# Weights of a mixture of experts: loading and splitting them in the integer alignment stage, on ACT and GpSimd

## The chip, the cores and the metric

The kernel runs on one core of one Trainium2 chip. The metric is device time in microseconds (us). A core has a matrix engine (PE, with PEld for its weight loads), a vector engine (DVE), a scalar engine (ACT), GpSimd (POOL) and a sync engine (SP); each has a program of its own, runs it in order, and waits for the others on counting semaphores. DMAs are issued here by SP and by ACT, each through a queue of its own.

## The reference

Four layers, each an attention-like block and a feed-forward block with gates, on 16 blocks of 128 rows by 256 columns. The change touches the weights of the last feed-forward (a mixture of 8 experts, two of them chosen per row, and one shared expert), and puts work into the fourth block, an int8 product behind a time-warp alignment.

```python
def _L1_ffn_ref(x, weight_q, weight_scale, bias):        # the integer product
    amax = jnp.max(jnp.abs(x2d), axis=-1, keepdims=True)
    x_scale = jnp.maximum(amax, EPS) / 127.0
    x_q = jnp.clip(jnp.round(x2d / x_scale), -128, 127).astype(jnp.int8)
    acc = dot_general(x_q, weight_q)                     # int32
    return acc * x_scale * weight_scale[None, :] + bias

def _L3_ffn_ref(x, router, experts_gate, experts_up, experts_down, shared_gate, shared_up, shared_down):
    shared_out = (silu(x @ shared_gate) * (x @ shared_up)) @ shared_down
    router_probs = softmax(x @ router)
    topk_probs, topk_idx = top_k(router_probs, 2)
    coef = sum(one_hot(topk_idx, E) * topk_probs[..., None], axis=2)
    gate = einsum('th,ehd->etd', x_flat, experts_gate)
    up = einsum('th,ehd->etd', x_flat, experts_up)
    expert_out = einsum('etd,edh->eth', silu(gate) * up, experts_down)
    return einsum('eth,te->th', expert_out, coef) + shared_out

x = x + tanh(g_xattn[1]) * _L1_xattn_ref(ctx_1024, layernorm(x))
x = x + tanh(g_ffn[1]) * _L1_ffn_ref(layernorm(x), ...)
...
x = x + tanh(g_ffn[3]) * _L3_ffn_ref(layernorm(x), ...)
```

## The kernel before, in words

The program is a row of stages: retention, switch attention, distances, warp, alignment with the int8 product (`stage_align_int8`), relative attention L2, low-rank feed-forward, attention L3, mixture (`stage_mixture_ffn`). Between two stages all engines meet, and GpSimd clears the semaphores; at a stage's start GpSimd raises each of the new ones by 16 (`prime`, L178), which is why most waits are for `after(n)`, that is n + 16. In every stage a loop runs over the 16 blocks, and each engine's order of work in it is written out by hand.

*The alignment stage* handles one block per step. PE multiplies the warp path by the context (L1259, into PSUM); DVE adds x to it (L1218), takes statistics (L198, L201); GpSimd makes rstd, the inverse root of the variance, with two tiny operations (`inverse_root`: L205, L207). Meanwhile DVE finishes the block before: L1225, then L1227 (PSUM times a weight-scale tile), L1229 (two SBUF tiles added), L1232 (the result). Then it normalizes the new block (L213, which waits for rstd) and quantizes it (L1236 to L1246). GpSimd runs nothing else in the loop, a `Fori` over 16 blocks (L1201). ACT computes nothing here: it issues the DMAs of weights of later stages (L1206), in the order low-rank (6 DMAs), L3 attention (8), mixture (9). SP issues the loads of x, context and path, two blocks ahead (L1174 to L1176), the stage's own weights, and the stores.

*The mixture weights* are float32 tiles, 128 partitions each: gate and up (1.05 MB each), shared gate and shared up (0.26 MB each), down with the shared down (1.31 MB), and a router of 8 KB; 3.94 MB in all. The low-rank weights are 0.66 MB, partly in rows of 256 bytes, those of L3 attention 1.31 MB. Products in the mixture stage use a split weight: hi, the weight rounded to the type fp32r, and lo, the weight less hi (`split_product`, L87 to L93). The split is made at the start of the mixture stage, ahead of its loop: ACT rounds gate, up and the shared ones in six operations (L2195) and DVE subtracts (L2159); DVE rounds down in five (L2156) and GpSimd subtracts (L2070). PE waits for all of it (L2243 to L2245). DVE's program then waits for the DMA of a table, `iota_in` (L2160), which SP issues third, behind x of blocks 0 and 1 (L2050 to L2052), and only then comes the statistic of block 0.

Of the kernel before, what the change touches and what calls it, by code (L numbers as in the profile page):

```python
# [7 lines left out]
ALU = mybir.AluOpType  # L8
ACT = mybir.ActivationFunctionType
AX = mybir.AxisListType  # L10
F32 = mybir.dt.float32
F32R = mybir.dt.float32r
# [5 lines left out]
B = 16  # L18
S = 128
D = 256  # L20
DT = D // 128
# [49 lines left out]
def after(n):  # L71


    return n + PRIME
# [71 lines left out]
class Kernel:  # L146


    def __init__(self, nc, ins, out):
        self.nc, self.ins, self.out = nc, ins, out  # L150
        self.unprimed, self.used = [], []
# [310 lines left out]
E = 8  # L462
# [675 lines left out]
                    pe.transpose(t_ps[:, 0:128], entry[:, :], k.ident[:, :]).then_inc(entry_T, 1)  # L1138


def stage_align_int8(k, x_in, path, x_out, later_weights):

    nc = k.nc
    ROUND = 1.5 * 2.0 ** 23
# [1 line left out]
    with ExitStack() as ctx:  # L1146
        sb = lambda n, s, t=F32: ctx.enter_context(nc.sbuf_tensor("int8_" + n, s, t))
        ps = lambda n, s, t=F32: ctx.enter_context(nc.psum_tensor("int8_" + n, s, t))
        sem = lambda n: k.semaphore(ctx, "int8_" + n)
        x = [sb(f"x{u}", [128, D]) for u in range(2)]  # L1150
        c = [sb(f"c{u}", [128, D]) for u in range(2)]
        p = [sb(f"p{u}", [128, S]) for u in range(2)]
# [16 lines left out]
        with nc.Block() as block:  # L1169
# [25 lines left out]
            @block.gpsimd  # L1195
            def _(pool):
                k.prime(pool)
                pool.tensor_copy(identb[:, :], k.ident[:, :]).then_inc(weights_cast, 1)
                pool.wait_ge(weights_in, after(48))
                pool.tensor_copy(w[:, :, :], w8[:, :, :].bitcast(I8)).then_inc(weights_cast, 1)  # L1200
                with pool.Fori(0, B) as b:  # L1201
                    ln.inverse_root(pool, b)

            @block.scalar
            def _(act):
                for w_later in later_weights:  # L1206
                    w_later.load(act)

            @block.vector
            def _(dve):  # L1210
# [753 lines left out]
HE = 128  # L1964


NT = E + 2


class MixtureWeights:  # L1970

    LOADED = 16 * 9

    def __init__(self, k, ctx):
        sb = lambda n, s: ctx.enter_context(k.nc.sbuf_tensor("mix_" + n, s, F32))
        self.ins = k.ins
        self.loaded = k.nc.alloc_semaphore("mix_weights_loaded")
        self.router = sb("w_router", [128, DT, E])
        self.gate, self.up = sb("w_gate", [128, DT, E, HE]), sb("w_up", [128, DT, E, HE])
        self.sgate, self.sup = sb("w_sgate", [128, DT, D]), sb("w_sup", [128, DT, D])  # L1980
        self.down = sb("w_down", [128, NT, D])

    def load(self, engine):
        w = lambda n: self.ins["L3_ffn_" + n]
# [11 lines left out]
def stage_mixture_ffn(k, x_in, x_out, weights):  # L1996
# [5 lines left out]
    with ExitStack() as ctx:  # L2002
# [2 lines left out]
        sem = lambda n: k.semaphore(ctx, "mix_" + n)  # L2005
        x = [sb(f"x{u}", [128, D]) for u in range(2)]
        xo = [sb(f"xo{u}", [128, D]) for u in range(2)]
        w_router, w_gate, w_up, w_down = weights.router, weights.gate, weights.up, weights.down
        w_sgate, w_sup = weights.sgate, weights.sup
        iota_j, base_e = sb("iota_j", [128, S]), sb("base_e", [128, E])  # L2010
        ln = LayerNorm(k, ctx, "mix_ln")
        xnT = sb("xnT", [128, DT, S])
        xnT_hi, xnT_lo = sb("xnT_hi", [128, DT, S], F32R), sb("xnT_lo", [128, DT, S], F32R)
        parts = lambda n, s: (sb(f"w_{n}_hi", s, F32R), sb(f"w_{n}_lo", s, F32R))
        gate_parts, up_parts = parts("gate", [128, DT, E, HE]), parts("up", [128, DT, E, HE])
        sgate_parts, sup_parts = parts("sgate", [128, DT, D]), parts("sup", [128, DT, D])
        down_parts = parts("down", [128, NT, D])
        z, top, top_i, top_f = sb("z", [128, E]), sb("top", [128, 8]), sb("top_i", [128, 8], mybir.dt.uint32), sb("top_f", [128, 8])
        zs, ez, total, rtotal = sb("zs", [128, E]), sb("ez", [128, E]), sb("total", [128, 1]), sb("rtotal", [128, 1])
        first, both, coef = sb("first", [128, E]), sb("both", [128, E]), sb("coef", [128, E])  # L2020
# [10 lines left out]
        consts, xT_ps, xT_ready, xT_lo_ready, logits, rstep, zs_ready, ez_ready, gu_done, act_ready, hid_ready = map(sem, (  # L2031
            "consts", "xT_ps", "xT_ready", "xT_lo_ready", "logits", "rstep", "zs_ready", "ez_ready", "gu_done", "act_ready", "hid_ready"))
        hT_ps, hT_hi_ready, hT_lo_ready, out_done, xo_ready = map(sem, ("hT_ps", "hT_hi_ready", "hT_lo_ready", "out_done", "xo_ready"))
        w_hi, w_lo, down_hi, down_lo = map(sem, ("w_hi", "w_lo", "down_hi", "down_lo"))

        four = lambda w, j: w[:, :, 4 * j:4 * j + 4, :]
        split = [(four(w, j), (four(p[0], j), four(p[1], j))) for j in range(2) for w, p in ((w_gate, gate_parts), (w_up, up_parts))]
        split += [(w[:, :, :], (p[0][:, :, :], p[1][:, :, :])) for w, p in ((w_sgate, sgate_parts), (w_sup, sup_parts))]
        with nc.Block() as block:

            @block.sync
# [21 lines left out]
            @block.gpsimd  # L2063
            def _(pool):
                k.prime(pool)
                pool.memset(base_e[:, :], math.e).then_inc(consts, 1)
                pool.wait_ge(consts, after(1))
                for c in range(0, NT, 2):
                    pool.wait_ge(down_hi, after(c // 2 + 1))
                    pool.tensor_tensor(down_parts[1][:, c:c + 2, :], w_down[:, c:c + 2, :], down_parts[0][:, c:c + 2, :].bitcast(F32),  # L2070
                                       ALU.subtract).then_inc(down_lo, 1)
                with pool.Fori(0, B) as b:
                    ln.inverse_root(pool, b)
                    pool.wait_ge(xT_ready, after(b + 1))
                    pool.wait_ge(gu_done, after(b * 3))
                    pool.tensor_tensor(xnT_lo[:, :, :], xnT[:, :, :], xnT_hi[:, :, :].bitcast(F32), ALU.subtract).then_inc(xT_lo_ready, 1)

                    pool.wait_ge(zs_ready, after(b + 1))
                    pool.wait_ge(rstep, after(b * RSTEPS))
                    pool.tensor_tensor(ez[:, :], base_e[:, :], zs[:, :], ALU.pow).then_inc(ez_ready, 1)  # L2080

            @block.vector
            def _(dve):
# [67 lines left out]
                    dve.scalar_tensor_tensor(xo[u][:, :], o_ps[:, 0:D], k.gates[:, 7:8], x[u][:, :],  # L2151
                                             ALU.mult, ALU.add).then_inc(xo_ready, 1)

                for j in range(5):
                    dve.wait_ge(weights.loaded, weights.LOADED)
                    dve.tensor_copy(down_parts[0][:, 2 * j:2 * j + 2, :], w_down[:, 2 * j:2 * j + 2, :]).then_inc(down_hi, 1)  # L2156
                for n, (w, (hi, lo)) in enumerate(split):
                    dve.wait_ge(w_hi, after(n + 1))
                    dve.tensor_tensor(lo, w, hi.bitcast(F32), ALU.subtract).then_inc(w_lo, 1)  # L2159
                dve.wait_ge(iota_in, after(16))  # L2160
                in_two_phases(dve, step)

            @block.scalar
            def _(act):
                def step(b, u, front=True, main=True):
                    if main:

                        act.wait_ge(table_in, after(b))
                        act.activation(table_pull[:, :], k.eps[:, :], ACT.Silu).then_inc(table_in, 1)
                        for j in range(3):  # L2170
                            act.wait_ge(gu_done, after(b * 3 + (j + 1)))
                            act.wait_ge(hid_ready, after(b * 3))
                            n = 512 if j < 2 else D
                            act.activation(act_g[:, 512 * j:512 * j + n], g_ps[j][:, 0:n], ACT.Silu).then_inc(act_ready, 1)  # L2174
                    def copy_hidden(j):
                        n = 4 if j < 2 else 2
                        act.wait_ge(hT_ps, after(b * 3 + (j + 1)))
                        act.wait_ge(out_done, after(b))
                        act.activation(hT_hi[:, 4 * j:4 * j + n, :], g_ps[j][:, 0:n * S].rearrange("p (m s) -> p m s", s=S),
                                       ACT.Copy).then_inc(hT_hi_ready, 1)  # L2180

                    if main:
                        copy_hidden(0)
                        copy_hidden(1)
                    if front:
                        act.wait_ge(xT_ps, after(b + 2))
                        act.wait_ge(gu_done, after(b * 3 + 3))
                        act.activation(xnT_hi[:, :, :], t_ps[:, 0:D].rearrange("p (t s) -> p t s", s=S), ACT.Copy)
                        act.activation(xnT[:, :, :], t_ps[:, 0:D].rearrange("p (t s) -> p t s", s=S), ACT.Copy).then_inc(xT_ready, 1)  # L2189
                    if main:  # L2190
                        copy_hidden(2)

                act.wait_ge(weights.loaded, weights.LOADED)
                for w, (hi, lo) in split:
                    act.activation(hi, w, ACT.Copy).then_inc(w_hi, 1)  # L2195
                in_two_phases(act, step)

            @block.tensor
            def _(pe):
# [41 lines left out]
                        last.then_inc(out_done, 1)  # L2241

                pe.wait_ge(weights.loaded, weights.LOADED)  # L2243
                pe.wait_ge(w_lo, after(len(split)))
                pe.wait_ge(down_lo, after(NT // 2))  # L2245
                in_two_phases(pe, step)


# [3 lines left out]
def build(nc, ins, out):  # L2252
    k = Kernel(nc, ins, out)
    with ExitStack() as ctx:
# [48 lines left out]
        stage_warp(k, dist, costs, steps, path)  # L2303
        k.clear_semaphores()
        L3_weights = AttentionWeights(k, ctx, "L3", False)
        low_rank_weights, mixture_weights = LowRankWeights(k, ctx), MixtureWeights(k, ctx)
        stage_align_int8(k, x_in, path, x, (low_rank_weights, L3_weights, mixture_weights))
        k.clear_semaphores()
        x, x_in = x_after(4), x
        bounce = [scratch(f"bounce{u}", ((S * (S + 1)) * H,)) for u in range(2)]  # L2310
# [43 lines left out]
```

## Time and profile before

| | us |
|---|---|
| median of three runs | 2166.54 |
| lowest and highest | 2166.14, 2167.79 |
| profiled execution: its span, first to last instruction | 2165.0 |
| PE busy in the span | 1479.0 (68%) |
| DVE busy in the span | 1407.6 (65%) |
| ACT busy in the span | 633.9 (29%) |
| GpSimd (POOL) busy in the span | 339.8 (16%) |

The page has the span of the profiled execution and no other time of it; the span is 1.54 us below the median of the runs. Times in the rows are microseconds from the span's start. The stages have different limits, so a stage's rows are read by themselves: what DVE or PE waits for there, and what stands next in its program.

### The profile page before, as it was taken

The page shows a single profiled execution, that of the slowest core. Times are in us where ns is not written, and L with a number is a line of the kernel's source. Part 1 is how long each engine was busy: PE and PEld are TensorE (multiplying, and loading weights), DVE is VectorE, ACT ScalarE, POOL GpSimd, SP SyncE. Part 2 cuts the span into 40 slices and gives each one's busy share as a digit, 9 for nine tenths or more (in the row PEclk, how much of TensorE's full clock was granted, in tenths as well). Part 3 has the DMA queues.
Part 4 walks back from the last instruction along what each step waited for, and adds up shares of the span by engine and source line. Part 5 has one row for each costly group of instructions (what it writes and reads, how often), then busy time and mean ns, then how long its engine had stood idle before and what let it go on. Part 6 is the DMA issues. An engine that isn't in the chain of part 4 may idle for free. (4 is left out here: it accounts for less than half of the span.)

```text
span 2165.0 us, 32942 instructions
## 1 busy us (share of the span) xinstructions
PE 1479.0 (68%) x9593; PEld 1171.9 (54%) x9593; DVE 1407.6 (65%) x3515; ACT 633.9 (29%) x2082; POOL 339.8 (16%) x472
## 2 busy tenths in 40 slices
PE   4769999999999760000234667667497777659998
PEld 2348888888888650000013445445286555538887
DVE  5866666666666476947574877877543777765555
ACT  2322121212121130000001655555343555443332
POOL 4740000000000010000011322322210010122221
PEclk9669999999999855555555666666598788869999
DMA  5530000000000141041622232232122111000000
GB/s 179 182 91 6 10 5 6 9 5 10 5 10 6 49 121 25 0 78 20 179 78 80 103 139 103 104 136 99 62 65 62 33 31 34 27 16 18 19 19 18
DMA packets 109582, 121.13 MB, mean 56 GB/s; under 512 B 13506, under 2 KB 101395, under 8 KB 105044
## 3 DMA queue, kind: packets, MB, share of 16 engines
q1 hardware_dynamic: 92048, 102.70, 15.4%
q10 hardware_dynamic: 17476, 17.75, 2.9%
q8 instruction: 25, 0.41, 0.1%
q14 instruction: 33, 0.27, 0.0%
HBM read 84.62 MB, written 35.80 MB: 56 GB/s over the span
## 5 line engine op out<-in xcount | busy, mean ns | idle before, releaser
L1770 PE MATMUL L_r_ps<-ident,L_prob 128*128 128x128 f32 x512 | 114.7, 382 | 138.6 <-ACT L_rel L1665 52.6
L698 DVE TENSOR_TENSOR moa_oe<-moa_y_ps,moa_ogT 128x1024 fp32r<-128x1024 f32 x128 | 155.3, 1223 | 76.6 <-PE moa_y_ps L765 74.8
L1770 PEld LDWEIGHTS L_r_ps<-ident,L_prob 128*128 128x128 f32 x512 | 81.3, 193 | 177.4 <-ACT L_rel L1665 63.4
L91 PE MATMUL moa_k_ps<-moa_w_out_hi,moa_oe 128*128 128x256 f32 x512 | 155.6, 304 | 11.9 <-DVE moa_oe L698 11.9
L1138 PE MATMUL warp_t_ps<-ident,warp_entry 128*128 128x128 f32 x1 | 0.5, 473 | 221.6 <-DVE warpb_hit L1121 221.6
L93 PE MATMUL moa_k_ps<-moa_w_out_hi,moa_oe 128*128 128x256 f32 x512 | 143.8, 281 | 0.0
L92 PE MATMUL moa_k_ps<-moa_w_out_lo,moa_oe 128*128 128x256 f32 x512 | 143.6, 280 | 0.0
L1644 ACT ACTIVATE L_xnT<-L_a_ps 128x256 f32<-128x256 f32 x32 | 12.3, 384 | 428.7 <-PE L_a_ps L1712 428.7
L1449 POOL TENSOR_TENSOR L_att<-L_masked,L_mask_add 128x512 f32<-128x512 f32 x64 | 86.7, 1364 | 227.3 <-DVE L_masked L1546 227.3
L1138 PEld LDWEIGHTS warp_t_ps<-ident,warp_entry 128*128 128x128 f32 x1 | 0.2, 183 | 221.9 <-DVE warpb_hit L1121 221.9
L91 PEld LDWEIGHTS moa_k_ps<-moa_w_out_hi,moa_oe 128*128 128x128 f32 x512 | 96.9, 189 | 24.7 <-issue 14.8
L1632 ACT ACTIVATE L_prob<-L_att,L_nmax 128x128 f32<-128x128 f32 x256 | 98.2, 389 | 34.9 <-DVE L_nmax L1552 34.9
L665 DVE COPY_PREDICATED moa_v_sel<-moa_onehot,moa_y_ps 128x512 f32<-128x512 int32 x112 | 82.3, 735 | 35.6 <-DVE moa_v_sel L665 29.4
L91 PE MATMUL moa_y_ps<-moa_w_value_hi,moa_xnT_hi 128*128 128x512 f32 x256 | 102.1, 399 | 0.0
L92 PE MATMUL moa_y_ps<-moa_w_value_lo,moa_xnT_hi 128*128 128x512 f32 x256 | 100.6, 393 | 0.0
L93 PE MATMUL moa_y_ps<-moa_w_value_hi,moa_xnT_lo 128*128 128x512 f32 x256 | 99.7, 389 | 0.0
L1509 DVE TENSOR_TENSOR L_prob<-L_prob,L_rtotal 128x512 f32<-128x512 f32 x128 | 96.3, 753 | 4.4
L92 PEld LDWEIGHTS moa_k_ps<-moa_w_out_lo,moa_oe 128*128 128x128 f32 x512 | 97.5, 190 | 0.0
L93 PEld LDWEIGHTS moa_k_ps<-moa_w_out_hi,moa_oe 128*128 128x128 f32 x512 | 97.0, 189 | 0.0
L1632 ACT ACTIVATE L_prob<-L_s_ps,L_smax 128x128 f32<-128x128 f32 x256 | 90.2, 383 | 0.6 <-PE L_r_ps L1770 0.4
L1757 PE MATMUL L_s_ps<-L_kz,L_qT 32*128 32x256 f32 x512 | 80.1, 498 | 13.6 <-DVE L_kz L1479 9.3
L715 ACT ACTIVATE moa_v_sel<-moa_y_ps 128x512 f32<-128x512 f32 x16 | 9.6, 598 | 262.4 <-PE moa_y_ps L93 262.4
(323 smaller groups left out, 4159.4 us busy)
## 6 DMA issues: line engine op xcount, KB each, us to landing
bounce<-L_rel SPq DMA_DIRECT2D x16, 1032.0 KB, 3.9
L_shifted<-bounce SPq DMA_DIRECT2D x16, 1024.0 KB, 4.8
ret_staged_values<-in_w_value_dram ACTq DMA_DIRECT2D x8, 512.0 KB, 3.8
ret_staged_outputs<-in_w_out_dram ACTq DMA_DIRECT2D x8, 512.0 KB, 3.9
ret_cT<-in_ctxT_pairs_dram SPq DMA_DIRECT2D x16, 256.0 KB, 2.9
L_x<-x_after SPq DMA_DIRECT2D x32, 128.0 KB, 2.1
L_cT<-in_ctxT_pairs_dram SPq DMA_DIRECT2D x32, 128.0 KB, 2.1
L_res<-x_after SPq DMA_DIRECT2D x32, 128.0 KB, 2.1
```

The lines of the kernel that those rows point to most:

```text
L91: pe.matmul(out, x_hi, w_hi, start=first, stop=False)
L92: pe.matmul(out, x_hi, w_lo, start=False, stop=False)
L93: return pe.matmul(out, x_lo, w_hi, start=False, stop=last)
L665: dve.copy_predicated(v_sel[:, :, :], onehot[:, e, :].bitcast(I32).unsqueeze(2).to_broadcast([128, MH, MD]), y_ps[e % 2][:, :, :].rearrang ...
L698: dve.tensor_tensor(oe[e % 2][:, :, :, :].rearrange("p a m s -> p a (m s)"), y_ps[e % 2][:, :, :].rearrange("p m s -> p (m s)").unsqueeze( ...
L715: act.activation(v_sel[:, :, :], y_ps[0][:, :, :].rearrange("p m (h k) -> p (m h) k", k=MD), ACT.Copy).then_inc(y_taken, 1)
L1449: pool.tensor_tensor(att[:, heads, :], masked[:, heads, :], mask_add[:, :].unsqueeze(1).to_broadcast([128, 4, S]), ALU.add).then_inc(added, 1)
L1509: dve.tensor_tensor(prob[:, heads, :], prob[:, heads, :], rtotal[:, heads].unsqueeze(2).to_broadcast([128, 4, S]), ALU.mult).then_inc(norm ...
L1632: last = act.activation(prob[:, h, :], source(h), ACT.Exp, bias=bias[:, h:h + 1], scale=scale, accum_out=total[:, h:h + 1])
L1644: act.activation(xnT[:, :, :], a_ps[:, 0:D].rearrange("p (t s) -> p t s", s=S), ACT.Copy).then_inc(xT_ready, 1)
L1757: last = pe.matmul(s_ps[r][:, 2 * half:2 * half + 2, :], qT[rows, half, :], kz[rows, half, :, :], start=True, stop=True, tile_position=(32 ...
L1770: last = pe.transpose(r_ps[g % 2][:, j, :], prob[:, 4 * g + j, :], k.ident[:, :])
```

## The change

The mixture object now owns the split tiles, for the rest of the program. The raw weights lie in a staging area that is given back behind the alignment stage. In that stage ACT issues the mixture's nine DMAs first, ahead of those of the low-rank stage and of L3 attention; then it waits for all nine and rounds the weights in 15 pieces of 128x512 (gate 4, up 4, shared gate, shared up, down 5). GpSimd's loop is written out, and behind the inverse root of block b it subtracts piece b, which waits for the rounding of piece b. From the mixture stage all splitting is taken out, with four semaphores; PE waits for the counter of the 15 subtractions instead.

```diff
-def stage_align_int8(k, x_in, path, x_out, later_weights):
+def stage_align_int8(k, x_in, path, x_out, later_weights, mixture):
...
-                with pool.Fori(0, B) as b:
+                for b in range(B):
                     ln.inverse_root(pool, b)
+                    if b < len(mixture.pieces):
+                        mixture.split_piece(pool, b)
 
             @block.scalar
             def _(act):
                 for w_later in later_weights:
                     w_later.load(act)
+                act.wait_ge(mixture.loaded, mixture.LOADED)
+                for n in range(len(mixture.pieces)):
+                    mixture.round_piece(act, n)
...
-    def __init__(self, k, ctx):
+    def __init__(self, k, ctx, staging):
...
+        self.gate_parts, self.up_parts = parts("gate", [128, DT, E, HE]), parts("up", [128, DT, E, HE])
...
+        self.gate, self.up = raw("w_gate", [128, DT, E, HE]), raw("w_up", [128, DT, E, HE])
...
+        self.pieces = []
+        for w, parts_of in ((self.gate, self.gate_parts), (self.up, self.up_parts)):
+            for t in range(DT):
+                for e in range(0, E, 4):
+                    self.pieces.append([a[:, t, e:e + 4, :] for a in (w, *parts_of)])
+        for w, parts_of in ((self.sgate, self.sgate_parts), (self.sup, self.sup_parts)):
+            self.pieces.append([a[:, :, :] for a in (w, *parts_of)])
+        for c in range(0, NT, 2):
+            self.pieces.append([a[:, c:c + 2, :] for a in (self.down, *self.down_parts)])
+
+    def round_piece(self, act, n):
+        w, hi, lo = self.pieces[n]
+        act.activation(hi, w, ACT.Copy).then_inc(self.rounded, 1)
+
+    def split_piece(self, pool, n):
+        w, hi, lo = self.pieces[n]
+        pool.wait_ge(self.rounded, n + 1)
+        pool.tensor_tensor(lo, w, hi.bitcast(F32), ALU.subtract).then_inc(self.split, 1)
...
-                for c in range(0, NT, 2):
-                    pool.wait_ge(down_hi, after(c // 2 + 1))
-                    pool.tensor_tensor(down_parts[1][:, c:c + 2, :], w_down[:, c:c + 2, :], down_parts[0][:, c:c + 2, :].bitcast(F32),
-                                       ALU.subtract).then_inc(down_lo, 1)
...
-                for j in range(5):
-                    dve.wait_ge(weights.loaded, weights.LOADED)
-                    dve.tensor_copy(down_parts[0][:, 2 * j:2 * j + 2, :], w_down[:, 2 * j:2 * j + 2, :]).then_inc(down_hi, 1)
-                for n, (w, (hi, lo)) in enumerate(split):
-                    dve.wait_ge(w_hi, after(n + 1))
-                    dve.tensor_tensor(lo, w, hi.bitcast(F32), ALU.subtract).then_inc(w_lo, 1)
                 dve.wait_ge(iota_in, after(16))
...
-                act.wait_ge(weights.loaded, weights.LOADED)
-                for w, (hi, lo) in split:
-                    act.activation(hi, w, ACT.Copy).then_inc(w_hi, 1)
...
                 pe.wait_ge(weights.loaded, weights.LOADED)
-                pe.wait_ge(w_lo, after(len(split)))
-                pe.wait_ge(down_lo, after(NT // 2))
+                pe.wait_ge(weights.split, len(weights.pieces))
...
-        low_rank_weights, mixture_weights = LowRankWeights(k, ctx), MixtureWeights(k, ctx)
-        stage_align_int8(k, x_in, path, x, (low_rank_weights, L3_weights, mixture_weights))
+        low_rank_weights = LowRankWeights(k, ctx)
+        with ExitStack() as staging:
+            mixture_weights = MixtureWeights(k, ctx, staging)
+            stage_align_int8(k, x_in, path, x, (mixture_weights, low_rank_weights, L3_weights), mixture_weights)
```

## Rows read from the trace of the kernel before

**Rows 1.** The page: the span.
```profile
span 2165.0 us, 32942 instructions
```

**Rows 2.** Timeline, mixture stage's opening (start us, duration, engine, what [idle before <-releaser]).
```profile
1926.53 0.42 SPq L2052 DMA_DIRECT2D mix_iota_j<-in_c_iota_dram  x1
...
1927.79 1.23 DVE L2159 TENSOR_TENSOR mix_w_gate_lo<-mix_w_gate,mix_w_gate_hi 128x1024 fp32r<-128x1024 f32 x1 [0.32 <-POOLq L178]
...
1928.93 2.30 DVE L2159 TENSOR_TENSOR mix_w_up_lo<-mix_w_up,mix_w_up_hi 128x1024 fp32r<-128x1024 f32 x1
...
1938.89 0.41 DVE L198 BATCH_NORM_STATS2 mix_ln_stats<-mix_x 128x6 f32<-128x256 f32 x1
...
1941.21 0.66 PE L2225 MATMUL mix_t_ps<-ident,mix_ln_xn 128*128 128x128 f32 x2 [19.13 <-DVE mix_ln_xn L213]
```

**Rows 3.** The chain that ended last, same place (start, duration, what).
```profile
1937.30 1.67 DVE mix_w_sup_lo L2159
```

**Rows 4.** Windows, whole alignment stage: busy PE, PEld, DVE, ACT, POOL, clock, DMA.
```profile
1046.50:1153.80 107.30, 33.54 (x96) 12.42 (x96) 70.76 (x224) 0.00 (x0) 12.74 (x34) 0.50 0.44 127
```

**Rows 5.** Timeline of the alignment stage's loop, block 4.
```profile
1079.62 0.55 POOL L207 TENSOR_TENSOR int_ln_rstd<-int_ln_ve,minus_half 128x1 f32<-128x1 f32 x1
...
1080.24 0.48 DVE L1227 SCALAR_TENSOR_TENSOR int_scaled<-int_a_ps,int_scale,int_w_scale 128x256 f32<-128x256 f32 x1 [0.78 <-PE int_a_ps L1272]
1080.76 0.42 DVE L1229 TENSOR_TENSOR int_biased<-int_scaled,int_bias 128x256 f32<-128x256 f32 x1
```

**Rows 6.** Waits of DVE, 1075 to 1150.7 (total us, times, longest us).
```profile
DVE int_xa L1218 <- issue: 2.0, 5, 0.4
```

**Rows 7.** Tile mix_iota_j: time of its DMA from issue to landing.
```profile
DMA to landing us min/median/max: 1.9/1.9/1.9
```

**Rows 8.** Timeline, start of the L3 attention stage.
```profile
1663.31 0.66 PE L1712 MATMUL L_a_ps<-ident,L_ln_xn 128*128 128x128 f32 x2 [8.10 <-DVE L_gbo L1519]
```

**Rows 9.** Line L2195, 128x512 (xcount: ns min/median/max, first and last start).
```profile
L2195 ACT ACTIVATE mix_w_sgate_hi<-mix_w_sgate x1: 613/613/613, 1929.5 to 1929.5; 128x512 fp32r<-128x512 f32 x1
```

**Rows 10.** Timeline, alignment stage's start; last, landing times of tile mix_w_down.
```profile
1062.83 0.41 DVE L213 TENSOR_SCALAR int_ln_xn<-int_xa,int_ln_mv,int_ln_rstd 128x256 f32<-128x256 f32 x1
...
1064.88 0.48 DVE L1218 SCALAR_TENSOR_TENSOR int_xa<-int_e_ps,gates,int_x 128x256 f32<-128x256 f32 x1
...
1065.80 1.63 ACTq L1993 DMA_DIRECT2D mix_w_down<-n_L_ffn_shared_down_dram  x1
...
1072.36 0.48 DVE L1218 SCALAR_TENSOR_TENSOR int_xa<-int_e_ps,gates,int_x 128x256 f32<-128x256 f32 x1 [1.77 <-PE int_e_ps L1259]
...
DMA to landing us min/median/max: 8.1/9.0/9.9
```

**Rows 11.** DMA view, 1047 to 1056, then 1064 to 1075 (q1, SP's: packets, MB).
```profile
DMA packets 3437, 2.19 MB, mean 244 GB/s; under 512 B 1765, under 2 KB 3372, under 8 KB 3437
...
DMA packets 4589, 3.56 MB, mean 324 GB/s; under 512 B 220, under 2 KB 4587, under 8 KB 4587
...
q1 hardware_dynamic: 1133, 0.91, 26.0%
```

**Rows 12.** Timeline of the retention stage, GpSimd beside DVE.
```profile
64.16 2.47 DVE L356 TENSOR_TENSOR ret_sc<-ret_sc_ps,ret_decay 128x512 f32<-128x512 f32 x4
...
64.80 2.35 POOL L329 TENSOR_TENSOR moa_w_out_lo<-ret_staged_outputs,moa_w_out_hi 128x1024 f32 x1
...
69.99 1.27 POOL L320 TENSOR_TENSOR ret_k_parts<-ret_cT,ret_k_rot 128x512 f32<-128x512 f32 x1
70.13 1.28 DVE L213 TENSOR_SCALAR ret_ln_xn<-ret_x,ret_ln_mv,ret_ln_rstd 128x256 f32<-128x256 f32 x1 [1.01 <-POOL ret_ln_rstd L207]
```

**Rows 13.** Timeline of L2 attention; last, line L1546 (ns min/median/max, first and last start).
```profile
1192.63 1.27 POOL L1449 TENSOR_TENSOR L_att<-L_masked,L_mask_add 128x512 f32<-128x512 f32 x1 [0.62 <-DVE L_masked L1546]
...
1193.07 1.38 DVE L1546 TENSOR_TENSOR L_masked<-L_att,L_mask_s 128x512 f32<-128x512 f32 x1
...
L1546 DVE TENSOR_TENSOR L_masked<-L_att,L_mask_s x64: 676/692/1384, 1188.4 to 1542.6; 128x512 f32<-128x512 f32 x64
```

More of the change, by code:

```diff
@@ L1972 @@
     LOADED = 16 * 9
-    def __init__(self, k, ctx):
-        sb = lambda n, s: ctx.enter_context(k.nc.sbuf_tensor("mix_" + n, s, F32))
+    def __init__(self, k, ctx, staging):
+        sb = lambda n, s, t=F32: ctx.enter_context(k.nc.sbuf_tensor("mix_" + n, s, t))
+        raw = lambda n, s: staging.enter_context(k.nc.sbuf_tensor("mix_" + n, s, F32))
+        parts = lambda n, s: (sb(f"w_{n}_hi", s, F32R), sb(f"w_{n}_lo", s, F32R))
         self.ins = k.ins
         self.loaded = k.nc.alloc_semaphore("mix_weights_loaded")
+        self.rounded, self.split = k.nc.alloc_semaphore("mix_weights_rounded"), k.nc.alloc_semaphore("mix_weights_split")
         self.router = sb("w_router", [128, DT, E])
-        self.gate, self.up = sb("w_gate", [128, DT, E, HE]), sb("w_up", [128, DT, E, HE])
-        self.sgate, self.sup = sb("w_sgate", [128, DT, D]), sb("w_sup", [128, DT, D])
-        self.down = sb("w_down", [128, NT, D])
+        self.gate_parts, self.up_parts = parts("gate", [128, DT, E, HE]), parts("up", [128, DT, E, HE])
+        self.sgate_parts, self.sup_parts = parts("sgate", [128, DT, D]), parts("sup", [128, DT, D])
+        self.down_parts = parts("down", [128, NT, D])
+        self.gate, self.up = raw("w_gate", [128, DT, E, HE]), raw("w_up", [128, DT, E, HE])
+        self.sgate, self.sup = raw("w_sgate", [128, DT, D]), raw("w_sup", [128, DT, D])
+        self.down = raw("w_down", [128, NT, D])
+        self.pieces = []
[14 more added lines that the diff above has]
+        pool.tensor_tensor(lo, w, hi.bitcast(F32), ALU.subtract).then_inc(self.split, 1)
     def load(self, engine):
@@ L2007, in stage_mixture_ffn @@
         xo = [sb(f"xo{u}", [128, D]) for u in range(2)]
-        w_router, w_gate, w_up, w_down = weights.router, weights.gate, weights.up, weights.down
-        w_sgate, w_sup = weights.sgate, weights.sup
+        w_router = weights.router
+        gate_parts, up_parts, down_parts = weights.gate_parts, weights.up_parts, weights.down_parts
+        sgate_parts, sup_parts = weights.sgate_parts, weights.sup_parts
         iota_j, base_e = sb("iota_j", [128, S]), sb("base_e", [128, E])
@@ L2013, in stage_mixture_ffn @@
         xnT_hi, xnT_lo = sb("xnT_hi", [128, DT, S], F32R), sb("xnT_lo", [128, DT, S], F32R)
[L2014 to L2017, printed above, removed]
         z, top, top_i, top_f = sb("z", [128, E]), sb("top", [128, 8]), sb("top_i", [128, 8], mybir.dt.uint32), sb("top_f", [128, 8])
@@ L2033, in stage_mixture_ffn @@
         hT_ps, hT_hi_ready, hT_lo_ready, out_done, xo_ready = map(sem, ("hT_ps", "hT_hi_ready", "hT_lo_ready", "out_done", "xo_ready"))
[L2034 to L2038, printed above, removed]
         with nc.Block() as block:
```

## The prediction

> **What bounds the kernel now.** The page comes first [rows 1]: one core, a span of 2165.0 us. The kernel is a row of stages with a barrier between them, so shares of the whole span say little; each stage has its own limit. The change touches two stages, so I read the timeline of each, then the waits, then the DMA view.
>
> The opening of the mixture stage [rows 2]: until 1938.89 DVE does nothing but weights, five casts and six subtractions. Only then comes the statistic of block 0 (L198), and PE gets its first transpose at 1941.21. The chain that ended last runs through these subtractions [rows 3], so a microsecond off them is one off the kernel. Their price is inflated: the same 128x1024 subtraction takes 1.23 us alone and 2.30 us once GpSimd's subtractions run beside it [rows 2].
>
> The alignment stage (1046.5 to 1153.8) looks empty: ACT is busy 0.00 us in it and GpSimd 12.74 of 107.3 [rows 4]. But its loop is a DVE chain. In an iteration of some 5.9 us DVE waits 0.78 us for PE ahead of L1227 [rows 5]; behind L1229 its only wait of any size is the loop branch, 2.0 us in five times [rows 6]. What delays L1229 therefore delays the stage in full.
>
> **What it removes.** From the mixture stage: DVE's casts and subtractions, ACT's six roundings and GpSimd's five subtractions (which run beside DVE's). The gain is DVE's: L198 of block 0 starts when its inputs are there. DVE's program then waits first for iota_in, the third DMA of SP's queue, behind both x: issued at 1926.53, landed 1.9 us later [rows 2, 7], so 1928.45. With some 0.05 us for the semaphore L198 starts at 1928.5 instead of 1938.89: **gain 10.4 us**. GpSimd's priming is over by then (it released L2159 at 1927.79, with one of its last semaphores [rows 2]), and PE's waits for the weights are long satisfied: iota is what is late next. PE's cold start stays: it idled 19 us before its first transposes and will have idled about 8, but after 8.10 us idle at the start of L3 attention two transposes take 0.66 us, just as the two at 1941.21 [rows 2, 8].
>
> **What it adds to the alignment stage.** Fifteen roundings of 128x512 on ACT, 0.61 us each by the row of the shared gate [rows 9]; ACT is empty there, so only the first can be on the path. Fifteen subtractions of 128x512 on GpSimd, 1.27 us each by undisturbed two-input operations of that size [rows 12, 13]. Each stands in GpSimd's program behind the inverse root of the same number. That makes two costs.
>
> *First, the wait.* Subtraction 0 waits for rounding 0, and that for all nine mixture DMAs. Behind it on GpSimd stands the inverse root of block 1, and for its rstd waits DVE's L213, which in the trace runs from 1062.83 to 1063.24 [rows 10]. When do the nine DMAs land? Before, they were last in ACT's queue and the last landed at 1065.80 + 9.9 = 1075.7 [rows 10]. Now 1.97 MB (low-rank 0.66, L3 attention 1.31, by the tiles' shapes) go behind them, and with it some 8/11 of the 0.91 MB that SP's queue moved from 1064 to 1075: 2.63 MB at the 324 GB/s of that stretch are 8.1 us [rows 11]: 1067.6. Half of the packets of the first stretch, which passed at 244 GB/s only, were under 512 bytes, and those of the low-rank weights are among the loads that go behind; at 244 GB/s it would be 10.8 us and 1064.9. I take **Tm = 1067**. The late bound: 3.94 MB and SP's 1.4 MB at 244 GB/s from 1047 on, 1068.9, plus a landing lag of about 1: 1070.
>
> From Tm: wake-up 0.1, rounding 0.61, subtraction 1.27, L205 0.19, L207 0.55 and 0.16 between them: rstd at Tm + 2.9. Now subtraction 1 goes ahead of L213 on what GpSimd and DVE share. The retention stage shows it in the same order: GpSimd's 128x512 operation starts at 69.99, behind its rstd, and L213 is recorded at 1.28 us instead of 0.41 and ends 0.15 us after it [rows 10, 12]. So L213 of block 1 ends at Tm + 2.9 + 1.25 + 0.15 = 1071.3, against 1063.24: 8.1 us. Part of it was lost anyway: block 3 waited for its path DMA, and L1218 came at 1072.36, 7.48 us after the one before instead of 5.75 [rows 10]. With everything later that load is in time: 1.7 us come back. **Cost 6.4 us.** Delays of the stage's own first loads hide in this wait.
>
> *Second, the port, in every later iteration.* In block 4 the subtraction would start with rstd's end, at 1080.14, and end at 1081.41 [rows 5]. L1227 reads PSUM and one SBUF tile; retention's L356 with such inputs stays at 0.62 us apiece beside GpSimd [rows 12]. L1229 reads two SBUF tiles, as L1546 does: that grew from 0.69 to 1.38 us beside L1449 and ended 0.55 us after it, so 0.14 us of its start-up overlapped [rows 13]. L1229 then ends at 1081.41 + 0.42 - 0.14 = 1081.69 instead of 1081.18: 0.5 us. Thirteen iterations (subtractions 2 to 14): **cost 6.5 us**. Bounds: nothing, if the operations slip past each other, and 13 times 1.0, if each subtraction starts just ahead of a DVE operation. I take 0.5, since the rows give both start times.
>
> The rule, weighed: the Trainium skill, page "SBUF — State Buffer", section "Who interferes with whom", says that a DVE instruction with two SBUF inputs has its second input through the read port of GpSimd, and that the later of the two is blocked until the first has finished whole. It speaks against this change. The row shows the block, less 0.14 us of overlap; by the rule to the letter each iteration would lose 0.64 us and the sum would be 1.8 us higher.
>
> *What is moved.* The six low-rank and eight L3 loads go behind the mixture's nine in ACT's queue. L2 attention runs until past 1542.6 [rows 13], the low-rank stage follows, and L3's first transpose is at 1663.31 [rows 8]; all landed by 1076 before, and the same bytes land by then again. That is a cover of over 460 us; without it PE would stand until they land. No DMA moves on SP's or GpSimd's queue. GpSimd's loop becomes straight code: 0, because GpSimd is idle for most of an iteration [rows 4]; a bound either way is a branch's 0.4 us an iteration [rows 6].
>
> **The sum**, on the profiled execution: 2165.0 - 10.4 + 6.4 + 6.5 = 2167.5. The median of the three runs is 1.54 above that span, so 2169.0: 2.5 us slower, 0.1%, which a measurement can hardly tell from no change (0.2%, or 4.3 us, is about what it can).
>
> **The rivals.**
> (a) No port cost: L1229 isn't held up. For it: the starts on GpSimd are rough in the trace. Against: [rows 12, 13]. 2169.0 - 6.5 = 2162.5.
> (b) It does what it is meant to do: both costs vanish, with the weights landed by 1061. Against: 3.94 MB in 13 us would need the whole of some 300 GB/s. 2166.54 - 10.4 = 2156.1.
> (c) The weights land late, on the slower side. Each microsecond past 1067 is one on the kernel; from Tm = 1068.9 it is slower by over 0.2%, and at 1070 it gives 2172.0. For it: the first stretch ran at 244 GB/s [rows 11].
> (d) Each subtraction takes a whole hold of the port: GpSimd starts some 0.5 us later than I place it and meets L1229 at its start. 13 by 1.0 instead of 6.5: 2175.5. Against: in [rows 12] it starts with rstd's end.
>
> **How the numbers follow.** Forecast 0.60 (by itself 2165.5 to 2172: Tm within 1.5 us, the port at 0.35 to 0.64); (a) 0.12; (b) 0.06; (c) 0.14; (d) 0.08. Faster by over 0.2% means below 2162.2: (b) and half of (a), 0.12. Slower means above 2170.9: most of (c), (d) and the forecast's upper edge, 0.28. Within 0.2%: 0.60. The range leaves out (b) and the far part of (d): 2161.8 to 2174.0.
>
> **What would show it.** L198 of block 0 of the mixture stage about 2 us after the iota DMA's issue (the gain); subtraction 0 some 0.8 us after the last mixture landing, and L213 of block 1 recorded at about 1.28 us (the wait); L1229 near 0.93 us instead of 0.42 in thirteen blocks (the port); iterations of 6.2 to 6.5 us. L1229 still at 0.42 makes me wrong by (a); a first subtraction before 1061 by (b), after 1070 by (c); iterations above 6.8 us by (d).

## The result, and the profile after

The changed kernel takes 2172.78 us (median of 6 runs, 2171.98 to 2175.34); the kernel before, 2166.34 (2164.36 to 2171.08). The ratio is 1.0027, 95% interval 1.0015 to 1.0038: slower by about 0.3%, some 6 us, where 2.5 us were forecast. The time lies in the range of the prediction, but one term of its sum, the wait, was some 3 us too small.

The span of the profiled execution, from the page (before: [rows 1]):

```profile
span 2170.2 us, 32896 instructions
```

To see where 5.2 us of span came from, I cut both spans at the first DMA that SP issues in each stage. In the changed kernel's timeline, SP alone (start us, duration, engine, what), these rows are:

```profile
1048.64 0.34 SPq L1174 DMA_DIRECT2D int_x<-x_after  x1
...
1171.89 0.83 SPq L1395 DMA_DIRECT2D L_x<-x_after  x2
...
1577.76 0.81 SPq L1849 DMA_DIRECT2D lr_x<-x_after  x2
...
1676.25 0.81 SPq L1395 DMA_DIRECT2D L_x<-x_after  x2
...
1940.41 0.81 SPq L2066 DMA_DIRECT2D mix_x<-x_after  x2
```

The same five in the kernel before:

```profile
1046.50 0.34 SPq L1174 DMA_DIRECT2D int_x<-x_after  x1
...
1153.79 0.83 SPq L1390 DMA_DIRECT2D L_x<-x_after  x2
...
1560.67 0.94 SPq L1844 DMA_DIRECT2D lr_x<-x_after  x2
...
1658.38 0.81 SPq L1390 DMA_DIRECT2D L_x<-x_after  x2
...
1925.66 0.82 SPq L2044 DMA_DIRECT2D mix_x<-x_after  x2
```

The stages' lengths (differences taken before rounding):

| stage | before, us | after, us | difference |
|---|---|---|---|
| all up to the alignment stage | 1046.5 | 1048.6 | +2.1 |
| integer alignment | 107.3 | 123.3 | +16.0 |
| L2 attention | 406.9 | 405.9 | -1.0 |
| low rank | 97.7 | 98.5 | +0.8 |
| L3 attention | 267.3 | 264.2 | -3.1 |
| mixture of experts | 239.3 | 229.8 | -9.6 |
| span | 2165.0 | 2170.2 | +5.2 |

So the mixture stage gave nearly what was expected, and the alignment stage took more. (Only the second and the last stage hold changed code; for the others see the end of the part on the prediction.)

**The mixture stage's opening** (timeline; [rows 2] answer to it):

```profile
1941.28 0.42 SPq L2074 DMA_DIRECT2D mix_iota_j<-in_c_iota_dram  x1
1942.54 0.11 POOL L2088 MEMSET mix_base_e<- 128x8 f32 x1 [22.39 <-issue]
1943.31 0.43 DVE L198 BATCH_NORM_STATS2 mix_ln_stats<-mix_x 128x6 f32<-128x256 f32 x1 [5.81 <-DMA mix_iota_j<-in_c_iota_dram]
...
1945.63 0.66 PE L2234 MATMUL mix_t_ps<-ident,mix_ln_xn 128*128 128x128 f32 x2 [8.66 <-DVE mix_ln_xn L213]
```

DVE's weight work is gone, and the statistic of block 0 starts 2.90 us after the stage's first DMA issue, where it was 13.23 (1938.89 - 1925.66): 10.3 us. The bracket names iota's DMA as what came last. PE's first two transposes take 0.66 us, as before.

**The alignment stage's start** (timeline, ACT's DMA issues, GpSimd and the first operations of the split):

```profile
1059.18 2.24 ACTq L2022 DMA_DIRECT2D mix_w_down<-n_L_ffn_shared_down_dram  x1
1061.45 0.69 ACTq L1814 DMA_DIRECT2D lr_u<-in_L_ffn_U_dram  x1
1062.17 1.64 ACTq L1815 DMA_DIRECT2D lr_u<-in_L_ffn_U_dram  x1
1063.85 2.90 ACTq L1816 DMA_DIRECT2D lr_v<-in_L_ffn_V_dram  x1
...
1072.03 0.45 ACTq L1323 DMA_DIRECT2D L_bo<-in_L_xattn_bo_dram  x1
1072.53 2.19 ACT L2005 ACTIVATE mix_w_gate_hi<-mix_w_gate 128x512 fp32r<-128x512 f32 x4 [254.07 <-issue]
1073.23 1.27 POOL L2010 TENSOR_TENSOR mix_w_gate_lo<-mix_w_gate,mix_w_gate_hi 128x512 fp32r<-128x512 f32 x1 [14.24 <-ACT mix_w_gate_hi L2005]
...
1075.25 1.27 POOL L2010 TENSOR_TENSOR mix_w_gate_lo<-mix_w_gate,mix_w_gate_hi 128x512 fp32r<-128x512 f32 x1
1075.32 1.35 DVE L213 TENSOR_SCALAR int_ln_xn<-int_xa,int_ln_mv,int_ln_rstd 128x256 f32<-128x256 f32 x1 [9.59 <-POOL int_ln_rstd L207]
```

The last landing of the mixture's weights, from the tile view of mix_w_down:

```profile
DMA to landing us min/median/max: 8.8/9.1/9.5
```

1059.18 + 9.5 = 1068.7 at the latest; but the first rounding starts at 1072.53. The idle time ahead of it ends in "issue", not in "DMA": ACT was not waiting for the weights. Its last DMA issue, that of L3's bias L_bo, ended at 1072.03 + 0.45 = 1072.48, and the rounding followed 0.05 us later. Fourteen issues of the low-rank and L3 loads stand between the last mixture load and the first rounding in ACT's own program.

**The loop** (timeline, two neighbouring blocks; [rows 5] answer to it; below, line L1234 in the tile view of int_biased: count, ns min/median/max, first and last start):

```profile
1080.34 1.27 POOL L2010 TENSOR_TENSOR mix_w_gate_lo<-mix_w_gate,mix_w_gate_hi 128x512 fp32r<-128x512 f32 x1
1080.44 0.48 DVE L1232 SCALAR_TENSOR_TENSOR int_scaled<-int_a_ps,int_scale,int_w_scale 128x256 f32<-128x256 f32 x1 [0.78 <-PE int_a_ps L1277]
1080.96 0.93 DVE L1234 TENSOR_TENSOR int_biased<-int_scaled,int_bias 128x256 f32<-128x256 f32 x1
...
1084.97 0.48 DVE L1223 SCALAR_TENSOR_TENSOR int_xa<-int_e_ps,gates,int_x 128x256 f32<-128x256 f32 x1 [0.43 <-issue]
1087.00 1.26 POOL L2010 TENSOR_TENSOR mix_w_gate_lo<-mix_w_gate,mix_w_gate_hi 128x512 fp32r<-128x512 f32 x1
...
1087.71 0.83 DVE L1234 TENSOR_TENSOR int_biased<-int_scaled,int_bias 128x256 f32<-128x256 f32 x1
...
1097.71 0.48 DVE L1223 SCALAR_TENSOR_TENSOR int_xa<-int_e_ps,gates,int_x 128x256 f32<-128x256 f32 x1 [0.40 <-issue]
```

```profile
L1234 DVE TENSOR_TENSOR int_biased<-int_scaled,int_bias x16: 424/840/928, 1064.7 to 1168.3; 128x256 f32<-128x256 f32 x16
```

The addition of the bias (L1229 before, L1234 now) grew from 0.42 to 0.83 or 0.93 us, by turns, and ends 0.28 us after the subtraction beside it (1088.54 against 1088.26). Two iterations take 12.74 us (1084.97 to 1097.71), where two took 11.82 before: 0.46 us an iteration. In the timeline of the kernel before:

```profile
1078.11 0.48 DVE L1218 SCALAR_TENSOR_TENSOR int_xa<-int_e_ps,gates,int_x 128x256 f32<-128x256 f32 x1
...
1084.18 0.48 DVE L1218 SCALAR_TENSOR_TENSOR int_xa<-int_e_ps,gates,int_x 128x256 f32<-128x256 f32 x1 [0.40 <-issue]
...
1089.93 0.48 DVE L1218 SCALAR_TENSOR_TENSOR int_xa<-int_e_ps,gates,int_x 128x256 f32<-128x256 f32 x1
```

### The profile page after: what moved, and what is told of

Its sections match the earlier page's. It is cut to its first block and busy times, and to the rows that moved or that the text cites. A ratio compares the mean times of both kernels' runs of the same rounds, so it can differ in the third digit from the quotient of the medians.

```text
span 2170.2 us, 32896 instructions
## 1 busy us (share of the span) xinstructions
PE 1474.7 (68%) x9593; PEld 1168.3 (54%) x9593; DVE 1402.2 (65%) x3504; ACT 636.0 (29%) x2091; POOL 347.5 (16%) x482
## 5 line engine op out<-in xcount | busy, mean ns | idle before, releaser
L2151 DVE SCALAR_TENSOR_TENSOR mix_hid<-mix_act_g,mix_coef,mix_u_ps 128x128 f32<-128x128 f32 x128 | 36.0, 344 | 63.6 <-ACT mix_act_g L2186 63.6
```

The lines of the kernel that those rows point to most:

```text
L2151: last = dve.scalar_tensor_tensor(hid[:, cols], act_g[:, cols], coef[:, 4 * j + e:4 * j + e + 1], u_ps[j][:, e * HE:e * HE + HE], ALU.mult ...
```

## The experiments

**The theory.** The loss in the alignment stage, 16.0 us, is two things. One is a wait at the start: GpSimd's first subtraction waits for ACT's first rounding, ACT gets to it only behind fourteen DMA issues, and GpSimd's inverse root of block 1, with all of DVE's chain, stands behind that. The other is a cost in every iteration: DVE's two-input addition is held up while GpSimd's subtraction reads. Rivals: the order of the loads or GpSimd's written-out loop costs something; the delay is the weights' landing alone; any work on GpSimd holds DVE up. Each kernel is compared below by its time and by the length of its alignment stage, cut as above.

| kernel | time (median), us | ratio to before, 95% interval | alignment, us |
|---|---|---|---|
| before (three series) | 2165.8 to 2166.3 | 1 | 107.3 |
| after | 2172.78 | 1.0027 (1.0015 to 1.0038) | 123.3 |
| e1_act_first | 2169.76 | 1.0017 (1.0008 to 1.0026) | 121.0 |
| e2_late | 2163.62 | 0.9992 (0.9983 to 1.0001) | 115.0 |
| e3_slot | 2164.79 | 0.9995 (0.9986 to 1.0004) | 116.1 |
| e4_late_slot | 2155.61 | 0.9957 (0.9943 to 0.9970) | 107.1 |
| e5_order_unrolled | 2167.95 | 1.0001 (0.9992 to 1.0010) | 107.3 |
| e6_write_only | 2166.10 | 0.9999 (0.9990 to 1.0008) | 117.4 |
| e7_iota_second | 2155.14 | 0.9942 (0.9928 to 0.9956) | 107.8 |

**Rounding ahead of the other loads (e1_act_first).** ACT issues the mixture's nine DMAs, waits, rounds, and only then issues the low-rank and L3 loads.

```diff
-                for w_later in later_weights:
-                    w_later.load(act)
+                mixture.load(act)
                 act.wait_ge(mixture.loaded, mixture.LOADED)
                 for n in range(len(mixture.pieces)):
                     mixture.round_piece(act, n)
+                for w_later in later_weights:
+                    if w_later is not mixture:
+                        w_later.load(act)
```

> The changed kernel, but ACT issues only the mixture's nine DMAs, waits for them, does the fifteen roundings, and issues the other 14 DMAs behind that. Theory W: the stall of GpSimd ends where ACT gets to its first rounding, and that was held up by the issue of 14 more DMAs: in the changed kernel's profile the last mixture load landed about 20.0 us after the stage's first DMA issue and the first rounding began 23.9 us after it. Here the rounding starts about 20.1 us after it, 3.8 us come back: 2169.0 us. Rival: what counts is the landing, and ACT's issue is hidden or is paid elsewhere: 2172.8 us, no change.

Measured: 2169.76 us. In the timeline the idle time ahead of ACT's first rounding now ends in the DMA:

```profile
1060.03 3.11 ACTq L2024 DMA_DIRECT2D mix_w_down<-n_L_ffn_shared_down_dram  x1
...
1069.25 2.19 ACT L2007 ACTIVATE mix_w_gate_hi<-mix_w_gate 128x512 fp32r<-128x512 f32 x4 [252.20 <-DMA mix_w_down<-n_L_ffn_shared_down_dram]
1069.96 1.27 POOL L2012 TENSOR_TENSOR mix_w_gate_lo<-mix_w_gate,mix_w_gate_hi 128x512 fp32r<-128x512 f32 x1 [9.85 <-ACT mix_w_gate_hi L2007]
1070.95 0.38 ACTq L1816 DMA_DIRECT2D lr_u<-in_L_ffn_U_dram  x1
...
1076.54 0.61 ACT L2007 ACTIVATE mix_w_down_hi<-mix_w_down 128x512 fp32r<-128x512 f32 x1
```

GpSimd waits 9.85 us instead of 14.24, and the rounding starts 21.7 us after the stage's first DMA issue (1047.57), not 23.9. That the issues held ACT up is so shown. The gain, 2.2 us of stage, is smaller than the hold of some 3.8 us (1068.7 to 1072.5) would let one think, because in this execution the weights themselves landed later: the last of their issues came 12.5 us after the stage's first one, against 10.5 in the changed kernel. The times alone would not settle it, since the intervals of the two ratios overlap; the rows do. The last two rows show something else: the first of the fourteen issues, which now stand behind all fifteen roundings in ACT's program, came at 1070.95, and the last rounding started only at 1076.54. The issues ran beside the roundings ahead of them.

**The split three blocks later (e2_late).** GpSimd takes piece n behind the inverse root of block n+3, with two pieces each in the last two blocks.

```diff
-                    if b < len(mixture.pieces):
-                        mixture.split_piece(pool, b)
+                    for n in {14: (11, 12), 15: (13, 14)}.get(b, (b - 3,) if b >= 3 else ()):
+                        mixture.split_piece(pool, n)
```

> The changed kernel, but GpSimd subtracts piece 0 behind the inverse root of block 3, piece 1 behind that of block 4 and so on, and two pieces behind each of blocks 14 and 15. Theory W: the wait for the rounding is gone from the path (9.6 us), the port cost stays, at 0.46 us an iteration, with some 1 us more where two pieces stand together: about 2164 us; GpSimd does not wait for ACT in the profile. Rival: the cost of the stage is that of loading 3.94 MB first, or of GpSimd's straight code; then moving the pieces gains little: 2170 to 2173 us.

Measured: 2163.62 us. The rounding is as late as in the changed kernel, and nobody waits for it: of L213 (tile view of int_ln_xn) none is longer than 0.41 us any more, while the addition of the bias stays slow.

```profile
L213 DVE TENSOR_SCALAR int_ln_xn<-int_xa,int_ln_mv,int_ln_rstd x16: 400/406/412, 1058.2 to 1154.9; 128x256 f32<-128x256 f32 x16
...
L1234 DVE TENSOR_TENSOR int_biased<-int_scaled,int_bias x16: 424/842/989, 1063.7 to 1158.9; 128x256 f32<-128x256 f32 x16
```

The stage is 8.3 us shorter than after the change: that much was saved by taking the wait away. What is left over the stage before, 7.7 us, is the cost by iteration, which is larger where two pieces stand together: there L1237, the next operation with two SBUF inputs, is held up too (1.27 and 1.37 us instead of 0.48).

**The split in a gap of DVE's chain (e3_slot).** Before each subtraction GpSimd waits for the last quantizing step of the block; the DVE operations that follow (L1223, L198, L201 of the changed kernel) read one tile in SBUF, the first of them beside one in PSUM.

```diff
                     if b < len(mixture.pieces):
+                        pool.wait_ge(step_done, after(b * 5 + 5))
                         mixture.split_piece(pool, b)
```

> The changed kernel, but GpSimd waits for DVE's last quantizing step of block b (L1251 of the changed kernel) before it subtracts piece b, so that the 1.27 us lie where DVE works on one SBUF input or on PSUM. Theory W: L1234 is back at 0.42 us in every block, L213 of block 1 at 0.41, iterations at 5.75 and 6.07 us; the wait for the rounding stays: 2172.8 - 6.1 - 0.9 = 2165.8 us. Rival: L1234 isn't slowed by the subtraction as such (GpSimd's time per iteration is what counts): iterations stay at 6.16 and 6.57 us, 2172 us.

Measured: 2164.79 us. The additions are back at their old length; the wait at the start is nearly the same (a row of the tile view, then one of the timeline).

```profile
L1235 DVE TENSOR_TENSOR int_biased<-int_scaled,int_bias x16: 424/425/426, 1065.3 to 1161.7; 128x256 f32<-128x256 f32 x16
...
1073.51 1.27 POOL L2011 TENSOR_TENSOR mix_w_gate_lo<-mix_w_gate,mix_w_gate_hi 128x512 fp32r<-128x512 f32 x1 [13.72 <-ACT mix_w_gate_hi L2006]
```

The stage is 7.2 us shorter than after the change: 13 x 0.46 = 6.0, and 0.9 of the one L213 that took 1.35 us. What is left over the stage before, 8.8 us, is the wait alone.

**Both (e4_late_slot).**

```diff
-                    if b < len(mixture.pieces):
-                        mixture.split_piece(pool, b)
+                    if b >= 3:
+                        pool.wait_ge(step_done, after(b * 5 + 5))
+                    for n in {14: (11, 12), 15: (13, 14)}.get(b, (b - 3,) if b >= 3 else ()):
+                        mixture.split_piece(pool, n)
```

> Both: pieces from block 3 on, two each at blocks 14 and 15, and each behind DVE's last quantizing step of its block. Theory W: both costs are gone and the gain in the mixture stage stays: 2172.8 - 9.6 - 6.1 = 2157 us, 9.3 us below the kernel before. Rival: something else in the change costs the alignment stage (order of the loads, straight code, tiles that live longer): it stays above 2160 us.

Measured: 2155.61 us, 0.9957 of the kernel before. The alignment stage is 107.1 us long, as if nothing had been put in it, though GpSimd does all of the splitting there (windows view over the stage: busy PE, PEld, DVE, ACT, POOL, clock, DMA; [rows 4] answer to it):

```profile
1047.25:1154.38 107.13, 33.50 (x96) 12.37 (x96) 71.18 (x224) 7.90 (x15) 31.31 (x49) 0.50 0.43 127
```

The two savings add up: 8.3 + 7.2 = 15.5, and together they give 16.1 us. So the two causes account for the whole loss of the stage, and this version beats both kernels.

**The side effects alone (e5_order_unrolled).** The kernel before, with the new order of loads and GpSimd's loop written out.

```diff
-                with pool.Fori(0, B) as b:
+                for b in range(B):
...
-        stage_align_int8(k, x_in, path, x, (low_rank_weights, L3_weights, mixture_weights))
+        stage_align_int8(k, x_in, path, x, (mixture_weights, low_rank_weights, L3_weights))
```

> The kernel before with two side effects of the change alone: the mixture's nine loads first in ACT's order of DMA issues, and GpSimd's alignment loop written out as straight code. No splitting is moved. My theory, by which both are free: within 1 us of the kernel before, 2166.3 us, alignment stage 107 us, and the first operation of the mixture stage's LayerNorm as late as before. Rival (late low-rank and L3 loads, or straight code on GpSimd, carry part of the loss): up to 2172 us, with an alignment stage of 109 us or more. If the order of the loads is also why the low-rank and L3 attention stages differ between the two kernels (L3 attention 267.3 us before, 264.2 after), L3 attention comes out near 264 here and the time near 2163.

Measured: 2167.95 us, ratio 1.0001 (0.9992 to 1.0010), alignment stage 107.3 us. The median is 2.2 us above that of the kernel before in the same series (2165.78), more than the 1 us allowed for, and the interval reaches as far; so the time alone would not settle it. The alignment stage does: in it both side effects are free. The later landing of the low-rank and L3 weights is hidden: the low-rank stage is 98.3 us long here and 97.7 before. L3 attention is 267.0 us long, as before: neither the order of the loads nor the written-out loop is what shortens it.

**Writing instead of subtracting (e6_write_only).** The changed kernel, each subtraction replaced by two memsets; the low parts are left out.

```diff
-        pool.tensor_tensor(lo, w, hi.bitcast(F32), ALU.subtract).then_inc(self.split, 1)
+        pool.memset(self.scratch[:, :], 0.0)
+        pool.memset(lo.bitcast(F32), 0.0).then_inc(self.split, 1)
```

> The changed kernel, where each subtraction of GpSimd is replaced by two memsets of together about 1.4 us (1000 and 512 columns), which read no SBUF; the low parts of the weights are left out (zero). My theory, that GpSimd's reading is what holds DVE's two-input operation up: the addition of the bias takes 0.42 us in every block again, L213 of block 1 is 0.41 us, and the time is 2172.8 less 13 x 0.46 and less about 1, some 2166 us. Rival (any GpSimd operation on SBUF of that length holds it up): the addition stays at 0.8 us or more in thirteen blocks, 2172 to 2175 us.

Measured: 2166.10 us, the time of my theory; but only one of its two signs came, and the microsecond that hangs on the other is less than the times can tell. Timeline of block 1 and of a later block, and line L1234 in the tile view:

```profile
1075.75 0.93 POOL L2011 MEMSET mix_scratch<- 128x1000 f32 x1
1075.84 1.45 DVE L213 TENSOR_SCALAR int_ln_xn<-int_xa,int_ln_mv,int_ln_rstd 128x256 f32<-128x256 f32 x1 [9.99 <-POOL int_ln_rstd L207]
1076.61 0.52 POOL L2012 MEMSET mix_w_gate_lo<- 128x512 f32 x1
...
1087.09 0.93 POOL L2011 MEMSET mix_scratch<- 128x1000 f32 x1
...
1087.82 0.42 DVE L1234 TENSOR_TENSOR int_biased<-int_scaled,int_bias 128x256 f32<-128x256 f32 x1
1087.96 0.52 POOL L2012 MEMSET mix_w_gate_lo<- 128x512 f32 x1
```

```profile
L1234 DVE TENSOR_TENSOR int_biased<-int_scaled,int_bias x16: 425/425/426, 1064.8 to 1163.0; 128x256 f32<-128x256 f32 x16
```

The addition, with two inputs in SBUF, runs at 0.42 us beside a memset, which reads nothing: being busy on SBUF is not enough to hold it up, and that leaves GpSimd's reading. L213, a scale and shift with one input tile, is held up by the memsets all the same: it takes 1.45 us and ends 0.16 us after the second (1077.29 against 1077.13); here I had expected 0.41. So the two operations are held up by different things, and the theory "reading alone" falls for L213. The Trainium skill, page "SBUF — State Buffer", section "Who interferes with whom", makes just this distinction: a DVE instruction with two SBUF inputs contends with a GpSimd instruction that reads, not with one that only writes, while tensor_scalar can run in a mode that takes the shared pair of ports whole. Both rows agree with it; in which mode L213 ran, no run here shows. The stage's 10.1 us over the one before are then the wait by e3, 8.8, the longer L213, 1.04, and a first split of 1.40 instead of 1.27 us, 0.1: 9.9.

**Iota ahead of the second block (e7_iota_second).** On top of e4_late_slot:

```diff
                 load(0, 0)
-                load(1, 1)
                 sp.dma_start(iota_j[:, :], k.ins["c_iota"]).then_inc(iota_in, 16)
+                load(1, 1)
```

> The kernel in which GpSimd splits three blocks late and after DVE's last quantizing step (2155.6 us), with the iota load of the mixture stage issued between x of block 0 and x of block 1 instead of behind both. My theory, that iota's landing is what comes last ahead of the stage's first LayerNorm: its statistic starts 0.43 us earlier, 2.45 us after the stage's first DMA issue instead of 2.87, and the time is some 0.4 us less, 2155.2. Rival (the x tile or GpSimd's priming is last, or nearly so): the start stays within 0.1 us and so does the time.

Measured: 2155.14 us. The opening of the mixture stage in its timeline:

```profile
1926.79 0.34 SPq L2068 DMA_DIRECT2D mix_x<-x_after  x1
1927.18 0.42 SPq L2075 DMA_DIRECT2D mix_iota_j<-in_c_iota_dram  x1
...
1929.10 0.43 DVE L198 BATCH_NORM_STATS2 mix_ln_stats<-mix_x 128x6 f32<-128x256 f32 x1 [5.36 <-DMA mix_iota_j<-in_c_iota_dram]
```

The statistic starts 2.31 us after the first DMA issue, against 2.86 in e4_late_slot (1924.79 - 1921.93): 0.55 us earlier, with 0.43 expected. Iota was what came last, as the prediction had it. In the time, 0.5 us is less than these runs can tell.

## Why the prediction came out as it did

The time, 2172.78 us, is 3.8 above the forecast of 2169.0, and above the forecast's own band (2165.5 to 2172). It lies in the stated range because that left room for (c) and (d), and neither of these is what happened: so far it is luck. By its steps:

**The gain** was sized right: 10.4 us forecast, 10.3 measured at L198. The stage as a whole is 9.6 us shorter; the rest of 0.8 us lies behind L198, where single executions differ by as much (from L198 to the end 226.1 us before, 226.9 after, 227.0 in e4 and 226.1 in e7). "Iota is what is late next" was right too (e7).

**The wait** was right in its mechanism and too small: 6.4 forecast, some 9.9 measured. L213 of block 1 ends at 1076.67, that is at 1074.5 counted from the kernel before's start of the stage, 11.3 us later than the 1063.24 of [rows 10], less what comes back in block 3. For that the sum has 1.7, by a wrong comparison: iterations take 5.75 and 6.07 us by turns (1072.36, 1078.11, 1084.18 and 1089.93 in the kernel before), and the 7.48 us up to block 3 fell on a turn of 6.07, so 1.4 comes back. (The stage's 16.0 less 13 x 0.46 leaves 10.0; e3's 8.8 with the 0.9 of L213 makes 9.7.) The step that failed is the first of its chain, "From Tm: wake-up 0.1, rounding 0.61". The landing itself was forecast well: 1067 against at most 1068.7 - 2.1 = 1066.6. But the rounding did not start 0.1 us behind it; it started 3.8 us behind it, since ACT still had DMAs to issue. The paragraph "What is moved" counted the loads that go behind the mixture's as transfers, and found them hidden for 460 us; it did not count that they are also instructions of ACT, and that the rounding is the next one after them. Nor did "ACT is empty there" hold: the view by engine doesn't count DMA issues as busy, and the row of the kernel before which shows ACT still issuing at 1065.80 stood in [rows 10]. e1 shows the hold, e2 and e3 the size of the whole wait (8.3 and 8.8).

**The port** was right: 0.5 us an iteration forecast from the start times in the trace of before, 0.46 measured (0.51 and 0.41 by turns). The rule to the letter, 0.64, would have been too much: the addition ends 0.28 us after the subtraction, not a full 0.42. The prediction also foresaw L213 of block 1 at 1.28 us; it took 1.35. e3, e6 and the sum of e2 and e3 confirm the term.

**Rivals.** (a), no port cost, is excluded by L1234; (d), a whole hold in each iteration, by its 0.83 to 0.93. (b) was not what the change does, but e4 reaches its time, 2155.6 against 2156.1, by other means: nothing waits for the weights, and the subtractions lie where DVE doesn't need the ports. (c), weights landing late, has the right side and size, 2172.0, and the wrong cause: they landed in time, and ACT was late. The chance should have stood with "the first rounding is late", whatever the reason.

**What was left out of the sum.** The stages whose code isn't touched differ by +2.1, -1.0, +0.8 and -3.1 us, together -1.2. In L3 attention the difference goes with TensorE's granted clock (windows view over that stage, before and after; columns as above):

```profile
1658.38:1925.66 267.28, 191.43 (x1184) 139.28 (x1184) 183.99 (x465) 133.84 (x609) 22.97 (x48) 0.81 0.11 32
```

```profile
1676.25:1940.41 264.16, 186.70 (x1184) 136.25 (x1184) 183.85 (x465) 133.34 (x609) 22.88 (x48) 0.83 0.11 32
```

The same 1184 matmuls take 4.7 us less of PE at a granted clock of 0.83 instead of 0.81; DVE and ACT are the same to 0.5 us. (The clock is a mean over the stage.) All seven kernels with the split in the alignment stage are shorter here, 263.7 (e4) to 266.1 us (e6), than the two with the split in the mixture stage, 267.3 (before) and 267.0 (e5). So part of this difference seems to go with the change, although the stage's code is the same; with one execution of each this is not shown, and the cause stays open. The part up to the alignment stage, the same code in all nine kernels, takes from 1046.5 (before) to 1049.6 us (e7): a single span carries up to 3 us that belong to no edit, about as much as the error of the wait.

## What to carry to other kernels

Here an engine that issued DMAs was held by its issues, though the profile doesn't count them as busy: when compute is put behind a row of loads on the same engine, ask when its last issue ends, not only when the data land. Work that is moved into an "empty" engine is hidden only if nothing of the chain stands behind its wait in that engine's program and nothing beside it needs the same ports; here putting it three blocks later and into a gap of DVE's chain turned a loss of 0.3% into a gain of 0.4%. Read such a change stage by stage, since a gain of 10 us in one stage and a loss of 16 in another look like "no change" in the total.

## What the runs showed of the hardware

A DMA issue on ACT's queue took between 0.40 and 3.03 us in the changed kernel, and one of 5.05 us stands in e1 (a shared-gate load at 1053.91); what sets the length of one, no run here shows. The 23 issues of the stage kept ACT until 23.8 us after the stage's start, and the rounding behind them had to wait, 3.8 us beyond the landing of its data. The other way round it did not hold: in e1 the issues behind the roundings started 5.6 us before the last rounding did (1070.95 against 1076.54). And a scale and shift of DVE (L213) took 1.45 us instead of 0.41 beside two memsets of GpSimd, held up across the border between them, while an addition with two SBUF inputs ran past the same memsets in 0.42 us.
